# Identity matmuls on TensorE in the waits ahead of the dense stretches of a mixture-of-experts, attention, mixture-of-experts kernel

## The chip, the cores and the metric

The kernel runs on the 8 cores of one Trainium2 chip (two dies of four cores). No core exchanges data with another. The metric is device time in microseconds of the slowest core; the time of the kernel before is the median of three runs.

## The reference

```
x: (4, 1024, 128) float32
x = x + 0.5 * ffn(layernorm(x))
x = x + attention(layernorm(x))       # 16 heads of 64, rotary, softmax, output projection
x = x + 0.5 * ffn(layernorm(x))       # same weights as the first

ffn(x):
    scores = sigmoid(x @ gate_w.T)                # 64 experts
    pick 4 of 8 groups (sum of each group's two best), then the 8 best experts
    w = 2.5 * picked scores / their sum           # 0 for experts not picked
    y = sum over all 64 experts e of w[:, e] * (silu(x @ We_gate[e]) * (x @ We_up[e])) @ We_down[e]
    return y + shared expert (same form, no weight)
```

All 64 experts (inner width 64) are computed densely for every token and weighted, most of them by zero.

## The kernel before

Each core owns 512 tokens of one of the four sequences; two cores share a sequence. The program has three stages, each a block of five engine programs (TensorE, VectorE or DVE, ScalarE or ACT, GpSimd or POOL, SyncE or SP for DMAs), and each block starts when the one before has ended on all engines of the core. The first feed-forward stage (`ffn_stage` with 8 tiles of 128 tokens, `subs` = 2 blocks of 512) computes all 1024 tokens of the sequence on both of its cores, since attention needs keys and values of all of them. The attention stage computes queries for the core's own 512 tokens. The second feed-forward stage has 4 tiles, `subs` = 1.

Products are made nearly exact in float32 by splitting each operand into a high and a low part (type fp32r): one product is three matmuls of 512 columns (`split_product`, lines 498, 499, 500 in the profile). Experts go in 32 pairs, and the shared expert as one more item. An item `k` is one pair and one block of 512 tokens: a gate product, an up product, a matmul that spreads the routing weights over the rows (`route`, line 528, for the first pairs only; the others get theirs by DMA), and a down product that accumulates into a bank of `y_ps`. Lines 268, 274, 330, 357, 394, 411, 415 and 418 are the elementwise steps of an item on the other engines.

A feed-forward stage goes as follows on TensorE:

1. It waits for the identity matrix (`ident_in`, which only the first stage loads, line 204), then for `xn_ready`, the normalised tokens from VectorE, and transposes them (`transposes`, line 494) into `turn_ps`, which is `y_ps` by another name.
2. When the high and low parts of the transposed tokens (`xt_evac`) and of the gate weights (`gw_split`, split on GpSimd after the `const_in` DMAs) are there, it computes the router's scores (lines 553 to 555, matmuls of 64 columns).
3. It computes gate and up of the first `loose` items (9 or 10), which need no routing weights; this is the first dense stretch. In that time VectorE picks the experts.
4. It transposes the routing weights (line 494 again, now from `ffn_tmp`) into `logit_ps`, and waits for `cwt_evac`, `cw_copied` and `selected`, while ACT and DVE copy and split them.
5. It runs the rest: for each item gate, route, up, and the down product of the item three places back. This is the second and long dense stretch, with a tail of transposes (line 583).

The attention stage starts with the transposes of the normalised tokens (line 1096) into `max_ps`, then projections (lines 1109 to 1111), values (lines 1123 to 1125), scores and so on, in an order written out by hand over steps `g`. `misc` is one PSUM bank, written by lines 1156 (turned maxima) and 1202 (softmax sums). Output products (line 1216) and the value bias (line 1131) are float32 matmuls, which the profile shows as two instructions each; all transposes are one instruction each.

On ACT, the copies of the projections (`raw_rows`, line 893) are queued behind line 927, which waits for the attention stage's constants.

Of the kernel before, what the change touches and what calls it, by code (L numbers as in the profile page):

```python
# [19 lines left out]
P = 128  # L20
# [35 lines left out]
def layernorm(dve, nc, x, scratch, xn, stat, seq, var_ready, std_ready, xn_ready, evacuate):  # L56

    n = x.shape[1]
    var, rstd, scr = (stat[:, i, 0:n] for i in range(3))
    flat = scratch.rearrange("p n d -> p (n d)")  # L60
    parts = flat[:, 0:6 * n].rearrange("p (n s) -> p n s", s=6)
    mean_var = flat[:, 6 * n:8 * n].rearrange("p (n s) -> p n s", s=2)
    for i in range(n):
        last = nc.vector.bn_stats(parts[:, i, :], x[:, i, :])
    seq(last)
    for i in range(n):
        last = nc.vector.bn_aggr(mean_var[:, i, :], parts[:, i, :])
    seq(last)
    nc.vector.tensor_scalar(var, mean_var[:, :, 1], EPS, None, ALU.add).then_inc(var_ready, 1)

    dve.wait_ge(std_ready, 1)
    seq(nc.vector.reciprocal(rstd, scr))
    seq(nc.vector.tensor_tensor(scr, rstd, rstd, ALU.mult))
    seq(nc.vector.tensor_tensor(scr, scr, var, ALU.mult))
    seq(nc.vector.tensor_scalar(scr, scr, -0.5, 1.5, ALU.mult, ALU.add))
    seq(nc.vector.tensor_tensor(rstd, rstd, scr, ALU.mult))
    for i in range(n):
        last = nc.vector.tensor_scalar(xn[:, i, :], x[:, i, :], mean_var[:, i, 0:1], rstd[:, i:i + 1],
                                       ALU.subtract, ALU.mult)
        if i % BLOCK == BLOCK - 1:  # L80
            last.then_inc(xn_ready, 1)
    for g in range(n // BLOCK):
        evacuate(g)


def ffn_stage(nc, sem_of, name, x_sb, w_lo, ident, ident_in, dram, cw_dram, tiles, split, load_x, store_x):

    subs = tiles // BLOCK
# [5 lines left out]
    with ExitStack() as ctx:  # L94
# [6 lines left out]
        bank = [ctx.enter_context(nc.psum_tensor(f"{name}_bank{i}", [P, BANK], F32)) for i in range(8)]  # L101
# [91 lines left out]
        turn_ps, logit_ps = y_ps, cwb_ps  # L193
# [175 lines left out]
        def _(dve):  # L369
# [11 lines left out]
            def x_low(g):  # L381
                dve.wait_ge(xt_hi, g + 1)
                nc.vector.tensor_tensor(x_lo[:, cols_of(g)], turn_ps[g][:], x_hi[:, cols_of(g)].bitcast(F32),
                                        ALU.subtract).then_inc(xt_evac, 1)

            layernorm(dve, nc, x_sb[:, 0:tiles, :], scores, xn, stat, seq, var_ready, std_ready, xn_ready, x_low)
            dve.wait_ge(const_in, 48)

# [102 lines left out]
        def _(pe):  # L491
            def transposes(dst, src, g, done):
                for i in range(BLOCK):
                    last = nc.tensor.transpose(dst[g][:, i * P:(i + 1) * P], src[:, BLOCK * g + i, :], ident[:])
                last.then_inc(done, 1)
# [46 lines left out]
                              first=n == SHARED, last=n == PAIRS - 1, skip_group_check=True).then_inc(down_done, 1)  # L542

            pe.wait_ge(ident_in, 16)
            for g in range(subs):
                pe.wait_ge(xn_ready, g + 1)
                transposes(turn_ps, xn, g, xt_done)
# [15 lines left out]
            for g in range(subs):  # L563
                pe.wait_ge(cw_ready, g + 1)
                transposes(logit_ps, tmp, g, cwt_done)
            pe.wait_ge(cwt_evac, subs)
            pe.wait_ge(cw_copied, subs)
            pe.wait_ge(selected, 1)
# [55 lines left out]
def attention_stage(nc, sem_of, name, x_sb, ident, dram, rden_dram):  # L624

    with ExitStack() as ctx:
# [6 lines left out]
        def ps(n, shape):  # L633
            return ctx.enter_context(nc.psum_tensor(f"{name}_{n}", shape, F32))
# [3 lines left out]
        o_ps, misc, proj, turned = ps("o_ps", [P, BANK]), ps("misc", [P, BANK]), ps("proj", [P, BANK]), ps("turned", [P, BANK])  # L638
# [309 lines left out]
        def _(dve):  # L948
# [8 lines left out]
            def x_low(g):  # L957
                dve.wait_ge(xt_hi, g + 1)
                nc.vector.tensor_tensor(x_lo[:, half_cols(g)], max_ps[:, g, :], x_hi[:, half_cols(g)].bitcast(F32),
                                        ALU.subtract).then_inc(xt_evac, 1)  # L960

            layernorm(dve, nc, x_sb[:], tmp, xn, stat, seq, var_ready, std_ready, xn_ready, x_low)

            def values_out(v):
# [119 lines left out]
        def _(pe):  # L1084
            misc_reads = []

            def take_misc(read, count):
# [2 lines left out]
                    pe.wait_ge(*misc_reads[-1])  # L1090
                misc_reads.append((read, count))

            for g in range(KH):
                pe.wait_ge(xn_ready, g + 1)
                for i in range(BLOCK):
                    last = nc.tensor.transpose(max_ps[:, g, i * P:(i + 1) * P], xn[:, BLOCK * g + i, :], ident[:])
                last.then_inc(xt_done, 1)
# [234 lines left out]
```

## Time and profile before

| | |
|---|---|
| median of 3 runs | 528.04 us (526.82 to 528.38) |
| the profiled execution | 527.88 us |
| span of its slowest core (core 0) | 526.1 us |
| spans of the 8 cores | 521.2 to 526.1 us |
| TensorE busy, core 0 | 467.4 us (89%) |
| VectorE busy | 367.3 us (70%) |
| ScalarE busy | 286.8 us (55%) |
| GpSimd busy | 264.1 us (50%) |
| mean granted TensorE clock, cores 0 to 7 | 0.936 to 0.949 |

All times in the profile are counted from the start of the core's span. TensorE's granted clock has two levels here, 1.00 (2.4 GHz) and 0.50 (1.2 GHz); a stretch that mixes them shows a value between. The column reads 1.00 from the span's start until the first change that the profiler recorded, whatever the level was; the durations of equal matmuls tell it there. The busy time of TensorE sums pipelined matmuls, so that a busy TensorE is not one at its peak.

### The profile page before, as it was taken

Reading aid. Unit: us, or ns where it says so; the run is one execution under the profiler, and the core shown is the slowest. Engines: PE = TensorE matmul, PEld = TensorE weight load, DVE = VectorE, ACT = ScalarE, POOL = GpSimd, SP = SyncE. Lnnn points to the kernel's source line nnn. Section 1 sums busy time; section 2 is a strip of 40 time slices with the busy share of each in tenths; the row PEclk is TensorE's granted clock in tenths of the full one; section 3 lists DMA queues with packets and bytes.
Section 4 is the critical chain, followed back from the end, with each engine's and each line's share of the span. In section 5 each row is a group of like instructions: output and inputs, shape, how many; then the busy total and the mean of one; then the engine's idle time right before and its main releaser. Section 6 shows DMA issues by size and latency. Waiting matters only on the chain. (4 is left out here: it accounts for less than half of the span.)

```text
span 526.1 us, 7104 instructions; the slowest of 8 cores (521.2 to 526.1 us)
## 1 busy us (share of the span) xinstructions
PE 467.4 (89%) x2191; PEld 303.1 (58%) x2191; DVE 367.3 (70%) x616; ACT 286.8 (55%) x467; POOL 264.1 (50%) x193
## 2 busy tenths in 40 slices
PE   1979999999999378699999999999999928799995
PEld 1857788888886265344444444444445416588883
DVE  4587987777776638879788878787851364378663
ACT  3684666666654434255555655555443225867772
POOL 1348766666664311338475656656371201456653
PEclk9997999999999669589999999999999965999998
DMA  6208356765440621220212212111010017097610
GB/s 170 63 15 196 108 151 182 170 166 154 128 110 1 182 55 40 50 51 20 52 44 49 56 35 61 31 51 41 22 22 0 22 29 219 10 208 241 162 47 21
DMA packets 31077, 45.17 MB, mean 86 GB/s; under 512 B 9344, under 2 KB 20608, under 8 KB 30912
## 3 DMA queue, kind: packets, MB, share of 16 engines
q1 hardware_dynamic: 31040, 44.72, 33.1%
q8 instruction: 18, 0.29, 0.3%
q14 instruction: 19, 0.16, 0.1%
HBM read 37.70 MB, written 0.68 MB: 73 GB/s over the span
## 5 line engine op out<-in xcount | busy, mean ns | idle before, releaser
L274 POOL TENSOR_TENSOR ffn_h_lo<-ffn_h,ffn_h_hi 128x512 fp32r<-128x512 f32 x62 | 80.1, 1293 | 63.1 <-ACT ffn_h_hi L330 63.1
L906 ACT ACTIVATE attn_p<-attn_st 128x1024 f32<-128x1024 f32 x64 | 65.5, 1023 | 56.6 <-PE attn_st L1180 55.1
L1006 DVE TENSOR_REDUCE attn_mx<-attn_max 128x2 f32<-128x1024 f32 x60 | 73.1, 1219 | 32.7 <-PE attn_max L1148 32.7
L498 PE MATMUL ffn_bank<-ffn_x_hi,ffn_w_hi 128*128 128x512 f32 x192 | 77.6, 404 | 0.0
L499 PE MATMUL ffn_bank<-ffn_x_hi,w_lo 128*128 128x512 f32 x192 | 77.5, 403 | 0.0
L500 PE MATMUL ffn_bank<-ffn_x_lo,ffn_w_hi 128*128 128x512 f32 x192 | 76.3, 397 | 0.0
L415 DVE TENSOR_TENSOR ffn_sgc<-ffn_bank,ffn_cw_wide 128x512 f32<-128x512 f32 x72 | 49.7, 690 | 32.6 <-ACT ffn_bank L357 32.0
L330 ACT ACTIVATE ffn_h_hi<-ffn_h 128x512 fp32r<-128x512 f32 x96 | 60.0, 625 | 17.1 <-DVE ffn_h L418 11.9
L357 ACT ACTIVATE ffn_bank<-ffn_bank 128x512 f32<-128x512 f32 x72 | 41.9, 582 | 50.0 <-PE ffn_bank L500 49.8
L1190 PE MATMUL attn_o_ps<-attn_p,attn_vp 128*64 128x512 f32 x256 | 69.0, 618 | 0.1
L828 POOL TENSOR_TENSOR attn_acc_p<-attn_acc_p,attn_p 128x1024 f32<-128x1024 f32 x22 | 58.3, 2649 | 11.1 <-ACT attn_p L906 10.7
L418 DVE TENSOR_TENSOR ffn_h<-ffn_sgc,ffn_bank 128x512 f32<-128x512 f32 x80 | 55.0, 687 | 2.9 <-PE ffn_bank L500 0.2
L817 POOL TENSOR_TENSOR attn_t<-attn_t,attn_rope 128x512 f32<-128x512 f32 x24 | 35.0, 1458 | 38.4 <-DMA attn_t<-attn_t 38.3
L261 POOL TENSOR_TENSOR w_lo<-ffn_raw,ffn_w_hi 128x384 fp32r<-128x384 f32 x32 | 33.7, 1059 | 18.6 <-ACT ffn_w_hi L307 18.6
L500 PEld LDWEIGHTS ffn_bank<-ffn_x_lo,ffn_w_hi 128*128 128x128 f32 x192 | 37.4, 195 | 8.9
L498 PEld LDWEIGHTS ffn_bank<-ffn_x_hi,ffn_w_hi 128*128 128x128 f32 x192 | 37.0, 193 | 8.8 <-issue 0.2
L499 PEld LDWEIGHTS ffn_bank<-ffn_x_hi,w_lo 128*128 128x128 f32 x192 | 37.0, 193 | 8.3
L498 PE MATMUL ffn_bank<-ffn_h_hi,ffn_w_hi 128*128 128x512 f32 x96 | 38.4, 400 | 3.1 <-POOL ffn_h_lo L274 3.1
L825 POOL TENSOR_TENSOR attn_acc_p<-attn_p 128x1024 f32<-128x1024 f32 x8 | 19.0, 2381 | 40.5 <-PE attn_misc L1202 38.6
L499 PE MATMUL ffn_bank<-ffn_h_hi,w_lo 128*128 128x512 f32 x96 | 38.0, 396 | 0.0
L500 PE MATMUL ffn_bank<-ffn_h_lo,ffn_w_hi 128*128 128x512 f32 x96 | 37.5, 391 | 0.0
L1172 PEld LDWEIGHTS attn_st<-attn_q_hi,attn_k_hi 64*128 64x128 f32 x128 | 12.1, 186 | 43.9 <-issue 23.4
(193 smaller groups left out, 859.4 us busy)
## 6 DMA issues: line engine op xcount, KB each, us to landing
ffn_cw_wide<-routing SPq DMA_DIRECT2D x72, 256.0 KB, 4.1
ffn_raw<-in_w_pairs SPq DMA_DIRECT2D x64, 192.0 KB, 6.9
attn_t<-attn_t SPq DMA_DIRECT2D x96, 64.0 KB, 2.0
attn_rden<-softmax_sums SPq DMA_DIRECT2D x14, 128.0 KB, 3.3
attn_w_raw<-in_w_kq SPq DMA_DIRECT2D x8, 128.0 KB, 2.6
attn_rope<-in_rope SPq DMA_DIRECT2D x1, 1024.0 KB, 7.1
x_sb<-in_x SPq DMA_DIRECT2D x2, 256.0 KB, 3.6
attn_p<-in_w_v SPq DMA_DIRECT2D x1, 512.0 KB, 4.7
```

What stands on the lines that cost most here:

```text
L274: nc.gpsimd.tensor_tensor(h_lo[:, i % H_RING, :], h[:, i % H_RING, :], h_hi[:, i % H_RING, :].bitcast(F32), ALU.subtract).then_inc(lo_done, 1)
L330: nc.scalar.activation(h_hi[:, i % H_RING, :], src, ACT.Copy).then_inc(hi_done, 1)
L357: nc.scalar.activation(dst, gate_ps[k % 2][:], ACT.Silu).then_inc(silu_done, 1)
L415: nc.vector.tensor_tensor(sgc[:, b, :], silu, factor, ALU.mult).then_inc(t_done, 1)
L418: nc.vector.tensor_tensor(h[:, i % H_RING, :], sgc[:, b, :], up_ps[b][:], ALU.mult).then_inc(h_done, 1)
L498: nc.tensor.matmul(out, hi, mov_hi, start=first, stop=False, **kw)
L499: nc.tensor.matmul(out, lo, mov_hi, start=False, stop=False, **kw)
L500: return nc.tensor.matmul(out, hi, mov_lo, start=False, stop=last, **kw)
L828: nc.gpsimd.tensor_tensor(acc_p[:], acc_p[:], slot(U, kb), ALU.add).then_inc(sum_pool, 1)
L906: nc.scalar.activation(p[:, g % RING, :, :], st[:], ACT.Exp, scale=HD ** -0.5).then_inc(exp_done, 1)
L1006: nc.vector.tensor_reduce(mx[:, qt, :, kh], max_out(U, n)[:], AX.X, ALU.max).then_inc(max_read, 1)
L1190: last = nc.tensor.matmul(o_ps[i * HD:(i + 1) * HD, :], vp[:, kb, at:at + HD], p[:, g % RING, i, :], start=(kb == 0), stop=(kb == KB - 1))
```

## The change

A helper `keep_busy` issues `n` float32 matmuls of the 128x128 identity by itself, 128 columns each, into a bank that nothing reads before it is written anew. It carries no wait and no semaphore. It is called at five places in the run of the program: in both feed-forward stages before the transposes of the tokens (8 matmuls in the first, 9 in the second) and after the transposes of the routing weights (7 and 10), and once at the head of the attention stage's TensorE program (12).

```diff
+WARM_FIRST, WARM_ROUTE, WARM_ATTENTION = (9, 8), (10, 7), 12
+
+
+def keep_busy(nc, bank, ident, n):
+
+    for _ in range(n):
+        nc.tensor.matmul(bank[:, 0:P], ident[:], ident[:], start=True, stop=True)
...
             pe.wait_ge(ident_in, 16)
+            keep_busy(nc, turn_ps[0], ident, WARM_FIRST[subs - 1])
             for g in range(subs):
                 pe.wait_ge(xn_ready, g + 1)
                 transposes(turn_ps, xn, g, xt_done)
...
                 pe.wait_ge(cw_ready, g + 1)
                 transposes(logit_ps, tmp, g, cwt_done)
+            keep_busy(nc, turn_ps[0], ident, WARM_ROUTE[subs - 1])
             pe.wait_ge(cwt_evac, subs)
             pe.wait_ge(cw_copied, subs)
             pe.wait_ge(selected, 1)
...
+            keep_busy(nc, misc, ident, WARM_ATTENTION)
             for g in range(KH):
                 pe.wait_ge(xn_ready, g + 1)
```

## Rows read from the trace of the kernel before

**Rows 1.** Cores: span and mean granted clock of the slowest.

```profile
core 0: 526.1 us, clock 0.936
```

**Rows 2.** Stretches of core 0: from:to, length, busy time (instructions) by engine, PEclk, DMA share, GB/s.

```profile
38.00:46.00 8.00, 7.01 (x17) 4.83 (x18) 5.75 (x8) 3.08 (x6) 7.20 (x6) 0.57 0.66 164
175.00:193.00 18.00, 9.99 (x28) 7.14 (x29) 7.16 (x27) 7.96 (x13) 5.06 (x4) 0.53 0.59 162
424.00:446.00 22.00, 11.61 (x38) 9.36 (x39) 11.32 (x58) 9.54 (x16) 1.99 (x4) 0.53 0.50 148
458.00:463.00 5.00, 4.72 (x14) 3.73 (x15) 4.29 (x8) 2.65 (x5) 0.00 (x0) 0.66 0.37 89
```

**Rows 3.** Timeline of core 0, first stage's start: start, duration, engine, line, operation.

```profile
10.21 2.25 PE L494 MATMUL ffn_bank<-ident,ffn_kept_sg 128*128 128x128 f32 x8 [10.21 <-DVE ffn_kept_sg L78]
...
12.79 0.39 PE L553 MATMUL ffn_bank<-ffn_gw_hi,ffn_x_hi 128*128 128x64 f32 x1 [0.34 <-DVE ffn_x_lo L383]
...
17.91 0.77 PE L498 MATMUL ffn_bank<-ffn_x_hi,ffn_sh_hi 128*128 128x512 f32 x1
...
21.47 0.44 PE L500 MATMUL ffn_bank<-ffn_x_lo,ffn_sh_hi 128*128 128x512 f32 x1
```

**Rows 4.** The instructions of the tile `ident` on core 0: its DMA.

```profile
L204 SPq DMA_DIRECT2D ident<-in_ident x1: 504/504/504, 1.8 to 1.8; - x1
...
DMA to landing us min/median/max: 4.3/4.3/4.3
```

**Rows 5.** Timeline of core 0: float32 matmuls of 128 columns, two instructions each.

```profile
192.86 1.95 PE L1131 MATMUL attn_max<-attn_wo,attn_p 128*128 128x128 f32 x16
...
425.08 0.80 PE L1216 MATMUL attn_turned<-attn_wo,attn_o_t 128*128 128x128 f32 x2 [0.71 <-DVE attn_o_t L1048]
```

**Rows 6.** Timeline of core 0 around the first routing wait, and this stage's last transposes.

```profile
35.64 0.66 PE L494 MATMUL ffn_bank<-ident,ffn_tmp 128*128 128x128 f32 x4 [0.96 <-DVE ffn_tmp L469]
...
37.99 0.69 PE L528 MATMUL ffn_bank<-ffn_cw,ffn_select 128*128 128x512 f32 x2 [1.69 <-DVE ffn_cw L474]
...
171.78 0.66 PE L583 MATMUL ffn_bank<-ident,ffn_y_t 128*128 128x128 f32 x4 [0.25 <-ACT ffn_y_t L366]
```

**Rows 7.** Core 6, the same places: a stretch and two rows of its timeline.

```profile
34.00:48.00 14.00, 9.24 (x40) 6.44 (x39) 10.56 (x14) 8.90 (x18) 12.41 (x10) 1.00 0.45 95
...
38.50 0.71 PE L528 MATMUL ffn_bank<-ffn_cw,ffn_select 128*128 128x512 f32 x2 [1.69 <-DVE ffn_cw L474]
...
171.76 0.66 PE L583 MATMUL ffn_bank<-ident,ffn_y_t 128*128 128x128 f32 x4 [0.25 <-ACT ffn_y_t L366]
```

**Rows 8.** Timeline of core 0, start of the attention stage.

```profile
178.51 1.11 PE L1096 MATMUL attn_max<-ident,attn_o_t 128*128 128x128 f32 x4 [6.08 <-DVE attn_o_t L78]
...
186.04 0.67 ACT L893 ACTIVATE attn_t<-attn_proj,attn_qk_bias 128x512 f32<-128x512 f32 x1
```

**Rows 9.** Timeline of core 0, start of the second feed-forward stage.

```profile
426.47 1.28 ACT L299 ACT_TABLE_LOAD   x1 [8.29 <-PEq L626]
...
430.54 1.09 PE L494 MATMUL ffn_bank<-ident,ffn_kept_sg 128*128 128x128 f32 x4 [4.66 <-DVE ffn_kept_sg L78]
...
436.64 0.42 PE L553 MATMUL ffn_bank<-ffn_gw_hi,ffn_x_hi 128*128 128x64 f32 x1 [5.01 <-POOL ffn_gw_lo L253]
```

**Rows 10.** Timeline of core 0 around the second routing wait, and the last transposes.

```profile
454.44 0.60 PE L494 MATMUL ffn_bank<-ident,ffn_tmp 128*128 128x128 f32 x4
...
458.28 1.09 PE L528 MATMUL ffn_bank<-ffn_cw,ffn_select 128*128 128x512 f32 x2 [3.25 <-DVE ffn_cw L474]
...
521.98 0.66 PE L583 MATMUL ffn_bank<-ident,ffn_y_t 128*128 128x128 f32 x4 [0.69 <-ACT ffn_y_t L366]
```

**Rows 11.** Core 4, second routing wait and end: a stretch and timeline rows.

```profile
452.00:461.00 9.00, 7.23 (x20) 5.71 (x21) 6.03 (x9) 4.73 (x9) 1.49 (x2) 0.62 0.48 104
...
453.77 1.22 PE L528 MATMUL ffn_bank<-ffn_cw,ffn_select 128*128 128x512 f32 x2 [3.27 <-DVE ffn_cw L474]
...
518.56 0.66 PE L583 MATMUL ffn_bank<-ident,ffn_y_t 128*128 128x128 f32 x4 [0.69 <-ACT ffn_y_t L366]
```

## The prediction

> **What bounds the kernel now.** I read the list of cores first [rows 1]: the eight cores do not talk to each other, so the time is that of the slowest, core 0 with a span of 526.1 us. The profiled execution's own time is 527.88 us, so 1.8 us lie around the span, and it is 0.2 us below the median of 528.04 us. TensorE is busy 89% of this span and the chain of waits runs mostly through its matmuls in the feed-forward stages. So a gain has to come out of TensorE's dense stretches or of what it waits for between them.
>
> Next I read TensorE's granted clock by stretches [rows 2]. With the levels 1.00 and 0.50, a stretch of 8 us at a mean of 0.57 was low for 8 x 0.43 / 0.5 = 6.9 us. In the same way the clock was low for 16.9 us in 175 to 193, 20.7 us in 424 to 446, and 3.4 us in 458 to 463. Each of these begins in or just behind a wait of TensorE, and the dense work behind it starts at half rate. At the very start the same is seen from durations alone [rows 3]: a 512-column matmul takes 0.77 us at 17.91 and 0.44 us from 21.47.
>
> The change puts work into five such waits. For each the reader should ask three things: whether the clock is still full when the wait begins, what TensorE does between the added work and the dense stretch, and whether that stretch sets the end.
>
> **The price of one added matmul.** The trace has no identity product, but it has float32 matmuls of 128x128 weights by 128 columns, two instructions each [rows 5]: 8 matmuls (16 instructions) took 1.95 us at the full clock, 0.244 us each. At the low clock I take twice that, 0.49 us. The nearest rows on the other side are the transposes at the low clock, 4 instructions in 1.09 us [rows 9], or 0.55 us for two, and a single float32 matmul standing alone at 425.08, which took 0.80 us [rows 5]. I choose 0.49 since the added ones run back to back. The bound below is the full-clock price, 0.244 us.
>
> **Start of the first stage, 8 matmuls.** The identity is issued at 1.8 and lands 4.3 us later, at 6.1 [rows 4]. The clock is low, so the eight end at 6.1 + 8 x 0.49 = 10.0 us. The transposes behind them, which wait for VectorE, start at 10.21 [rows 3]. Cost 0, with 0.2 us to spare; at 0.55 each it is 0.3 us late, at 0.80 each 2.3 us. What is queued behind is the transposes, then the scores, then the whole routing chain on VectorE, so lateness here goes to the end. The gain: between 12.79 and 17.91 TensorE runs 64-column score matmuls without a gap, and this did not bring the full clock; it came only after 3.6 us of 512-column matmuls [rows 3]. I read from it that a short run of 128-column matmuls, followed by transposes and those scores, does not bring it either. Gain 0. Bounds: from +0.3 (late) to the halved scores, (17.91 - 12.79) / 2 = 2.6 us, since the routing chain starts from them. A faster first dense stretch alone gives nothing there, because the transposes at its end already wait for VectorE's chain.
>
> The Trainium skill, "TensorE: Matmul & The Clock Gate", Part 1, says that the default state is throttled and that activity releases the throttle; taken plainly, the eight matmuls are activity and would release it, which speaks for the 2.6 us. Taken by the row of the scores they would not. I keep the row, and this rule is a rival below.
>
> **First routing wait, 7 matmuls.** Here the clock is still full when the wait begins. TensorE sits idle 1.69 us between its transposes and 37.99 [rows 6], waiting for VectorE's `cw`. Seven at 0.244 us are 1.71 us: they just fill it, cost 0 (up to 0.2 us if they run a little long). What holds the clock I judge from core 6, whose clock stayed at 1.00 from 34 to 48 through the same wait [rows 7]: it had the same idle stretch, only the moment was another. So the drop on core 0 was a near thing, and filling the wait should prevent it. What that is worth I can read directly. From the first line 528 to the last transposes core 0 took 171.78 - 37.99 = 133.8 us with 6.9 us of low clock [rows 2, 6], core 6 took 171.76 - 38.50 = 133.3 us with none [rows 7]. The gain is therefore 0.5 us, not half of 6.9 (3.4 us, the upper bound), because in this stretch TensorE waits anyway for the first hidden products of GpSimd and VectorE. Lower bound 0.
>
> **Start of the attention stage, 12 matmuls.** TensorE is idle for 6.08 us before 178.51 [rows 8]. Twelve take 2.9 us at the full clock, 5.9 at the low one: covered, or late by what the block's start takes away from those 6.08, under 1 us. This lateness has a cover: ACT takes the first projection (line 893) only at 186.04, 7.5 us after the transposes start [rows 8], as it is queued behind a wait for constants. The same cover swallows the gain. Transposes and the first projection may run at the full clock, but then TensorE waits again until 186, and I expect the clock low in the dense stretch behind, as before. Gain 0, cost 0; if the cover went, up to 1 us.
>
> **Start of the second feed-forward stage, 9 matmuls.** The block starts at about 426.5; 9 x 0.49 = 4.4 us end at 430.9, and the transposes were at 430.54 [rows 9]: late by 0.4 us (3.2 at 0.80 each). On core 0 it is hidden, for the scores start only at 436.64, after 5.01 us of waiting for the gate weights' DMA and their split [rows 9]. In these 5 us TensorE does nothing, so whatever clock the nine brought should be gone, and the low stretch of 20.7 us [rows 2] stays but for its head. Gain 0, cost 0. On cores whose constants land earlier it is a loss of 0.4 us, but those are the short ones (down to 521.2 us).
>
> **Second routing wait, 10 matmuls.** The clock is full at 454.44, TensorE is idle for 3.25 us before 458.28 [rows 10], and ten take 2.4 us: cost 0. The clock was low for 3.4 us behind it [rows 2]. Upper bound of the gain: half of it, 1.7 us; lower bound 0. Between them I use core 4, where it was low for 9 x 0.38 / 0.5 = 6.8 us [rows 11]: 518.56 - 453.77 = 64.8 us from the first line 528 to the last transposes, against 521.98 - 458.28 = 63.7 us on core 0 [rows 10]. So 3.4 us more of the low clock cost 1.1 us, and I take that for core 0's 3.4 us as well. Core 4 would save 2.2 us.
>
> **The sum** for core 0: 0 + 0.5 + 0 + 0 + 1.1 = 1.6 us, a span of 524.5 us. With the 1.8 us around it that is 526.3 us, and 526.4 us on the scale of the median. A slowest core whose second wait is like core 4's would save a microsecond more; I put 0.3 us for that and predict **526.1 us**.
>
> **The rivals.** (a) The starts count too, chance 0.12: the eight matmuls bring the full clock and the scores run in half the time, 526.1 - 2.6 = 523.5 us. For it: nothing in the trace excludes that float32 products of 128 columns count where 64-column scores did not. Against it: those scores [rows 3]; and it must happen on every core that would otherwise be slowest. The rule of the Trainium skill named above speaks for it. (b) The change does not do what it says, chance 0.22: identity products do not hold the clock through the waits, or it falls a few microseconds later, or the other engines take the gain. Then 528.0 us, at best 527.3. For it: core 6's small difference of 0.5 us. Against it: core 4's 1.1 us. (c) The bursts overrun, chance 0.10, the one that ends on the other side: at 0.80 us each the first burst ends at 6.1 + 6.4 = 12.5, 2.3 us late, so 526.1 + 2.3 = 528.4, and 530.0 if the clock gives nothing back. It starts to cost above (10.21 - 6.1) / 8 = 0.51 us each, and outweighs the gain above 0.51 + 1.6 / 8 = 0.71 us each. My own case has 0.56, with a range of 525.2 to 527.2 us.
>
> **How the numbers follow.** A change within 0.3% (1.6 us, 526.4 to 529.6) is about what a measurement of this kernel can't tell from none. Of my case two thirds lie below 526.4, with (a) that makes 0.50 faster; one third, all of (b) and half of (c) stay within, 0.44; slower is 0.06, from the worse half of (c). The range reaches to (a) and to the milder side of (c): 523.6 to 528.6 us.
>
> **What would show it.** Right: PEclk at 1.00 behind both routing waits (38 to 46 and 458 to 463 on core 0), 16 new instructions at about 0.24 us apart ending before the transposes at 10.2, no change of the low stretches at 181 to 193 and 432 to 446, and on every core 133.3 us and about 62.6 us from the first line 528 to the last transposes of the two feed-forward stages. Wrong: scores that take half of their 5.1 us, which is (a); transposes that start after 10.5 on core 0, which is (c); or a low clock behind the filled waits, which is (b).

## The result and the profile after

| | before | after |
|---|---|---|
| median of 12 runs each | 528.11 us | 525.41 us |
| ratio, 95% interval | | 0.9955 (0.9943 to 0.9967) |
| profiled execution | 527.88 us | 524.83 us |
| spans of the 8 cores in it | 521.2 to 526.1 us | 514.7 to 523.0 us |

The kernel became faster by 0.45%, or 2.4 us by the ratio. 526.1 us was predicted. Disturbed executions, which last 539 us and more here and in the experiments, are left out of the ratios.

The slowest core is now core 4. First its stretches (from:to, length, busy time and count for PE, PEld, DVE, ACT and POOL, granted clock, DMA share, GB/s), around the two routing waits:

```profile
38.00:46.00 8.00, 5.60 (x27) 3.80 (x26) 5.12 (x6) 4.25 (x9) 7.59 (x7) 1.00 0.45 94
```

```profile
455.00:463.00 8.00, 6.71 (x29) 5.01 (x29) 6.59 (x11) 5.62 (x11) 1.67 (x2) 1.00 0.47 109
```

The clock is full behind both waits, where [rows 2] had 0.57 and 0.66. The two stretches around the starts of the other stages answer to the middle two of [rows 2], which had 0.53 each:

```profile
175.00:193.00 18.00, 10.34 (x46) 7.81 (x45) 7.48 (x32) 7.85 (x14) 5.47 (x7) 0.72 0.51 166
```

```profile
425.00:446.00 21.00, 16.30 (x67) 13.68 (x67) 13.03 (x68) 11.97 (x22) 2.00 (x4) 0.76 0.51 156
```

They still hold low stretches, only shorter. On core 0 itself, which [rows 2] are of, the second of them was low for 13.6 us (22 x 0.31 / 0.5) in place of 20.7:

```profile
424.00:446.00 22.00, 17.97 (x69) 15.25 (x70) 13.75 (x71) 12.34 (x22) 1.99 (x4) 0.69 0.45 149
```

Next the timeline of core 4 at the five places; line 92 is the added matmul, two instructions each. Lines 503, 563, 507, 537 and 594 were 494, 553, 498, 528 and 583.

```profile
6.21 3.78 PE L92 MATMUL ffn_bank<-ident 128*128 128x128 f32 x16 [6.21 <-DMA ident<-in_ident]
11.39 2.14 PE L503 MATMUL ffn_bank<-ident,ffn_kept_sg 128*128 128x128 f32 x8 [1.41 <-DVE ffn_kept_sg L78]
14.01 0.39 PE L563 MATMUL ffn_bank<-ffn_gw_hi,ffn_x_hi 128*128 128x64 f32 x1 [0.48 <-DVE ffn_x_lo L392]
...
19.12 0.77 PE L507 MATMUL ffn_bank<-ffn_x_hi,ffn_sh_hi 128*128 128x512 f32 x1
...
37.00 0.66 PE L503 MATMUL ffn_bank<-ident,ffn_tmp 128*128 128x128 f32 x4 [0.87 <-DVE ffn_tmp L478]
37.49 1.73 PE L92 MATMUL ffn_bank<-ident 128*128 128x128 f32 x14
39.35 0.70 PE L537 MATMUL ffn_bank<-ffn_cw,ffn_select 128*128 128x512 f32 x2
...
172.61 0.66 PE L594 MATMUL ffn_bank<-ident,ffn_y_t 128*128 128x128 f32 x4 [0.25 <-ACT ffn_y_t L375]
...
427.11 3.52 PE L92 MATMUL ffn_bank<-ident 128*128 128x128 f32 x18 [0.63 <-PEq L637]
431.05 0.73 PE L503 MATMUL ffn_bank<-ident,ffn_kept_sg 128*128 128x128 f32 x4 [0.42 <-DVE ffn_kept_sg L78]
434.73 0.42 PE L563 MATMUL ffn_bank<-ffn_gw_hi,ffn_x_hi 128*128 128x64 f32 x1 [2.95 <-POOL ffn_gw_lo L262]
...
452.82 2.40 PE L92 MATMUL ffn_bank<-ident 128*128 128x128 f32 x20
456.23 0.73 PE L537 MATMUL ffn_bank<-ffn_cw,ffn_select 128*128 128x512 f32 x2 [1.01 <-DVE ffn_cw L483]
...
518.91 0.66 PE L594 MATMUL ffn_bank<-ident,ffn_y_t 128*128 128x128 f32 x4 [0.69 <-ACT ffn_y_t L375]
```

The first burst (3.78 us) ends at 9.99 and the transposes follow at 11.39. The burst in the first routing wait ends at 39.2 and the route matmul starts at 39.35, 2.35 us behind the transposes, exactly as before (37.99 - 35.64 in [rows 6]). The second routing burst leaves 1.01 us free. From the first line 537 to the last line 594 it is 172.61 - 39.35 = 133.3 us and 518.91 - 456.23 = 62.7 us; before, core 0 had 133.8 and 63.7 us [rows 6, 10], and core 4 itself 134.6 and 64.8 us [rows 11]. Of core 4 before, for the first stage:

```profile
37.39 0.71 PE L528 MATMUL ffn_bank<-ffn_cw,ffn_select 128*128 128x512 f32 x2 [1.69 <-DVE ffn_cw L474]
...
39.76 0.63 PE L499 MATMUL ffn_bank<-ffn_x_hi,w_lo 128*128 128x512 f32 x1
...
171.95 0.66 PE L583 MATMUL ffn_bank<-ident,ffn_y_t 128*128 128x128 f32 x4 [0.25 <-ACT ffn_y_t L366]
```

The low duration of 0.63 us in the second row shows that the low clock has begun: by the trace's record 2.3 us behind the route matmul. In the changed kernel the scores of the first stage still take 5.1 us on this core (14.01 to 19.12).

Core 1, the shortest, shows what the slowest does not:

```profile
5.79 3.78 PE L92 MATMUL ffn_bank<-ident 128*128 128x128 f32 x16 [5.79 <-DMA ident<-in_ident]
9.62 0.76 PE L503 MATMUL ffn_bank<-ident,ffn_kept_sg 128*128 128x128 f32 x4
10.65 0.66 PE L503 MATMUL ffn_bank<-ident,ffn_kept_sg 128*128 128x128 f32 x4 [0.27 <-DVE ffn_kept_sg L78]
11.88 0.27 PE L563 MATMUL ffn_bank<-ffn_gw_hi,ffn_x_hi 128*128 128x64 f32 x1 [0.58 <-DVE ffn_x_lo L392]
...
15.72 0.77 PE L507 MATMUL ffn_bank<-ffn_x_hi,ffn_sh_hi 128*128 128x512 f32 x1
```

Here the burst did bring the full clock: a score matmul lasts 0.27 us in place of 0.39, and all scores take 3.8 us in place of 5.1. Then the clock fell again, for the first 512-column matmul has its low duration of 0.77 us. On cores 5 and 7 too the scores of the first stage were faster (4.8 and 4.1 us), and in the second stage a score matmul lasts 0.27 us on five cores; on all of these the clock fell again within a few microseconds.

### The profile page after: what moved, and what is told of

The parts are those of the page before. It is cut to its first block and busy times, and to the rows that moved or that the text cites. A ratio compares the mean times of both kernels' runs of the same rounds, so it can differ in the third digit from the quotient of the medians.

```text
span 523.0 us, 7286 instructions; the slowest of 8 cores (514.7 to 523.0 us)
## 1 busy us (share of the span) xinstructions
PE 476.5 (91%) x2283; PEld 312.8 (60%) x2283; DVE 367.2 (70%) x616; ACT 287.5 (55%) x467; POOL 266.3 (51%) x193
## 5 line engine op out<-in xcount | busy, mean ns | idle before, releaser
L828 POOL TENSOR_TENSOR attn_t<-attn_t,attn_rope 128x512 f32<-128x512 f32 x24 | 36.2, 1508 | 34.6 <-DMA attn_t<-attn_t 34.4
L836 POOL TENSOR_TENSOR attn_acc_p<-attn_p 128x1024 f32<-128x1024 f32 x8 | 19.0, 2380 | 41.0 <-PE attn_misc L1214 39.2
```

## The experiments

All ratios are to the kernel before, run on the same chip. The first four experiments below shared one chip and its runs of the kernel before, the next four another, and the last ran by itself.

**Only the routing bursts.**

```diff
-WARM_FIRST, WARM_ROUTE, WARM_ATTENTION = (9, 8), (10, 7), 12
+WARM_FIRST, WARM_ROUTE, WARM_ATTENTION = (0, 0), (10, 7), 0
```

> Only the two bursts in the routing waits are kept (10 and 7 matmuls), the three at the stages' starts are left out. My theory, that these two carry the gain of the slowest core: from the first route matmul to the last transposes 133.3 us in the first stage and 62.7 us in the second on every core, full clock behind both waits, and a ratio to the kernel before of 0.996 to 0.997 (1.6 to 2.1 us). The rival, that the starts carry it (their bursts did bring the full clock on some cores of the changed kernel): ratio 0.998 or more.

Measured: 525.32 us, ratio 0.9941 (0.9922 to 0.9960). On all eight cores it is 133.2 to 133.3 us and 62.7 us, and the clock is full behind both waits. Its slowest core, core 5:

```profile
455.00:463.00 8.00, 6.71 (x31) 5.11 (x30) 6.24 (x10) 5.64 (x12) 1.27 (x2) 1.00 0.38 84
38.00:46.00 8.00, 5.60 (x31) 4.20 (x30) 5.07 (x7) 4.31 (x9) 8.00 (x7) 1.00 0.42 110
```

These two bursts alone give as much as the whole change. The gain, 3.1 us (2.1 to 4.1), is somewhat more than I expected. The stages account for 1.5 us on core 0 of before, but for 3.4 us on its core 4: 134.6 - 133.3 and 64.8 - 62.7. What it comes to for the slowest core can be estimated: take from every core what its two stretches last above 133.3 and 62.7 us, and see which core is then the slowest. That brings the slowest span down by 1.5 us in the profile before, and by 2.4 and 2.7 us in the two profiles further down whose routing waits are unfilled too (only the starts; only the attention stage).

**Only the bursts at the starts of the feed-forward stages.**

```diff
+WARM_FIRST, WARM_ROUTE, WARM_ATTENTION = (9, 8), (0, 0), 0
```

> Only the two bursts at the starts of the feed-forward stages are kept (8 and 9 matmuls). My theory: on cores where the clock rises during the burst the scores run faster, and those cores end 2 to 3 us earlier, but a core where it doesn't sets the time, so the ratio is 0.998 to 1.000. The rival, that the starts carry the gain of the whole change: ratio 0.997 or less, with the slowest core among those whose scores ran faster.

Measured: 527.49 us, ratio 0.9981 (0.9964 to 0.9999). The scores of the first stage took 3.1 to 4.3 us on cores 0, 2 and 5 and 5.1 us on the others; those three had spans of 519.4, 520.0 and 521.9 us. The slowest, core 3 (525.4 us), was not among them, and had the low clock behind its first routing wait again:

```profile
38.00:46.00 8.00, 4.47 (x15) 2.78 (x14) 4.96 (x7) 4.25 (x9) 8.00 (x7) 0.78 0.34 74
```

So the starts' bursts work on some cores, and of that the time, which is the slowest core's, gained 1.0 us (0.1 to 1.9).

**Transposes in place of matmuls in the routing waits.**

```diff
+WARM_FIRST, WARM_ROUTE, WARM_ATTENTION = (0, 0), (20, 14), 0
...
-            keep_busy(nc, turn_ps[0], ident, WARM_ROUTE[subs - 1])
+            for _ in range(WARM_ROUTE[subs - 1]):
+                nc.tensor.transpose(turn_ps[0][:, 0:P], ident[:], ident[:])
```

> As the kernel with only the routing bursts, but each burst is made of twice as many transposes of the identity (20 and 14, one instruction each, so that the instructions are equal in number) in place of matmuls. If transposes don't count as activity for the clock: it is low behind both waits on most cores, as in the kernel before, 63.6 to 64.9 us from the first route matmul to the last transposes of the second stage, ratio 0.999 to 1.001. If they hold it like matmuls: 62.7 us, 133.3 us and the ratio of the kernel with only the routing bursts, 0.996 to 0.997.

Measured: 525.79 us, ratio 0.9960 (0.9937 to 0.9983); 133.2 to 133.3 us and 62.6 to 62.7 us on all cores. Core 0, timeline (line 577 is the burst) and stretch:

```profile
451.25 2.35 PE L577 MATMUL ffn_bank<-ident 128*128 128x128 f32 x20
454.66 0.73 PE L537 MATMUL ffn_bank<-ffn_cw,ffn_select 128*128 128x512 f32 x2 [1.06 <-DVE ffn_cw L483]
```

```profile
454.00:463.00 9.00, 8.06 (x34) 6.24 (x35) 8.06 (x13) 5.72 (x11) 2.74 (x3) 1.00 0.48 95
```

Twenty transposes in 2.35 us kept the full clock as ten float32 matmuls did in 2.40 us. The Trainium skill, "TensorE: Matmul & The Clock Gate", Part 4, says that a transpose doesn't count as a busy TensorE in the same way and that the full clock doesn't engage for it. This trace does not bear that out for keeping a full clock; whether transposes bring one from the low level wasn't tried.

**The routing bursts doubled.**

```diff
+WARM_FIRST, WARM_ROUTE, WARM_ATTENTION = (0, 0), (20, 14), 0
```

> As the kernel with only the routing bursts, but with 20 and 14 identity matmuls in them. It prices one of them where the wait no longer covers it. At 0.244 us each the first burst takes 3.4 us in a wait of 1.7 and the second 4.9 in a wait of 3.3, so that the first route matmul comes 1.7 and 1.6 us later behind the transposes than before, and the ratio is 0.997 + 3.3/528, or 1.003. At 0.21 us each: 1.2 and 0.9 us later, ratio 1.001. If a late start here is made up for by other engines that were behind anyway, the delay is seen at the first route matmul but the ratio stays at 0.997.

Measured: 525.95 us, ratio 0.9957 (0.9936 to 0.9978), not 1.003. Core 0:

```profile
35.84 0.66 PE L503 MATMUL ffn_bank<-ident,ffn_tmp 128*128 128x128 f32 x4 [0.91 <-DVE ffn_tmp L478]
36.33 3.29 PE L92 MATMUL ffn_bank<-ident 128*128 128x128 f32 x28
39.38 0.70 PE L537 MATMUL ffn_bank<-ffn_cw,ffn_select 128*128 128x512 f32 x2
...
171.45 0.66 PE L594 MATMUL ffn_bank<-ident,ffn_y_t 128*128 128x128 f32 x4 [0.25 <-ACT ffn_y_t L375]
...
449.81 4.63 PE L92 MATMUL ffn_bank<-ident 128*128 128x128 f32 x40
454.19 0.71 PE L537 MATMUL ffn_bank<-ffn_cw,ffn_select 128*128 128x512 f32 x2
...
516.45 0.66 PE L594 MATMUL ffn_bank<-ident,ffn_y_t 128*128 128x128 f32 x4 [0.69 <-ACT ffn_y_t L375]
```

Forty instructions in 4.63 us, the last of them 0.27 us long, are 0.112 us apart: 0.224 us for one matmul. The first route matmul comes 39.38 - 35.84 = 3.5 us behind the transposes, 1.2 us later than with 7, but the stretch behind it is 132.1 us, shorter by the same 1.2. This wait has slack, since TensorE waits behind the route matmul for VectorE's first products anyway: on core 0 0.65 and 1.62 us with 7 matmuls, and 0 and 1.32 us with 14. In the second stage it comes 1.0 us later and the stretch is 62.3 us, shorter by 0.45: half is made up.

**Only the burst of the attention stage.**

```diff
+WARM_FIRST, WARM_ROUTE, WARM_ATTENTION = (0, 0), (0, 0), 12
```

> Only the burst of 12 at the head of the attention stage. My theory, by the prediction's own step: the clock falls later (the low stretch around 180 to 192 us is some 3 us shorter), but ACT takes the first projection only at about 186, and the time doesn't change: 253 us from the last transposes of the first stage to the last output product, as before, ratio 0.999 to 1.001. The rival, that this burst carries part of the gain: 252 us or less, ratio 0.998 or less.

Measured: 527.91 us, ratio 1.0000 (0.9984 to 1.0015). The slowest core, core 7, stretch and ScalarE's timeline (line 904 was 893):

```profile
175.00:193.00 18.00, 9.87 (x44) 7.52 (x44) 7.81 (x33) 8.44 (x13) 4.77 (x8) 0.66 0.57 152
```

```profile
187.49 1.05 ACT L938 ACTIVATE attn_p<-attn_v_bias 128x1024 f32<-128x1024 f32 x1 [4.44 <-DMA attn_wo<-in_wo]
188.45 0.67 ACT L904 ACTIVATE attn_t<-attn_proj,attn_qk_bias 128x512 f32<-128x512 f32 x1
```

The mean clock of the stretch rose from 0.53, which this core had before as core 0 had [rows 2], to 0.66, and nothing came of it: ScalarE waited 4.44 us for a DMA before it took the projection.

**A longer burst at the first start.**

```diff
+WARM_FIRST, WARM_ROUTE, WARM_ATTENTION = (9, 12), (10, 7), 12
```

> The whole change, with 12 in place of 8 matmuls at the start of the first stage. The burst then lasts 12 x 0.448 = 5.4 us at the low clock, from about 6.1 to 11.5. If a longer burst brings the full clock more surely: the scores (5.12 us at the low clock) take 2.6 to 4 us on more than the three of eight cores of the changed kernel, and the slowest core gains up to 2 us, less what the burst delays the transposes where the tokens are ready before 11.5: ratio 0.992 to 0.995. If it only delays: transposes up to 1.3 us later on the cores that had them at 10 us, no more cores with fast scores, ratio 0.996 to 0.998.

Measured: 524.33 us, ratio 0.9926 (0.9903 to 0.9949). On all eight cores the scores took 2.7 to 3.6 us, none 5.1. Core 1:

```profile
6.15 4.36 PE L92 MATMUL ffn_bank<-ident 128*128 128x128 f32 x24 [6.15 <-DMA ident<-in_ident]
...
12.56 0.27 PE L563 MATMUL ffn_bank<-ffn_gw_hi,ffn_x_hi 128*128 128x64 f32 x1
...
15.30 0.47 PE L507 MATMUL ffn_bank<-ffn_x_hi,ffn_sh_hi 128*128 128x512 f32 x1
```

Twelve low-clock matmuls would last 5.4 us; these lasted 4.36, since the clock rose on the way. The slowest core, core 3 (523.5 us), shows that the filled routing wait of the second stage is not proof against everything:

```profile
455.13 0.72 PE L537 MATMUL ffn_bank<-ffn_cw,ffn_select 128*128 128x512 f32 x2 [1.33 <-DVE ffn_cw L483]
```

```profile
456.00:460.00 4.00, 3.81 (x11) 2.69 (x10) 3.75 (x6) 2.50 (x5) 0.00 (x0) 0.61 0.41 100
```

In the 1.33 us that the burst left open, and a short wait behind it, the clock fell once more, and it took this core 64.2 us to the last transposes in place of 62.7. So did core 7. Core 6 took 64.3 us as well, but at the full clock: 21 us behind its route matmul TensorE waited for a product of GpSimd, and why that was late is open.

```profile
472.59 0.47 PE L507 MATMUL ffn_bank<-ffn_h_hi,ffn_w_hi 128*128 128x512 f32 x1 [1.35 <-POOL ffn_h_lo L283]
```

**The wait ahead of the second stage's scores filled.**

```diff
+WARM_SCORES = 8
...
+            if subs == 1:
+                keep_busy(nc, gate_ps[0], ident, WARM_SCORES)
             pe.wait_ge(gw_split, 2)
```

> The whole change, plus 8 identity matmuls in the second feed-forward stage between the transposes and the wait for the gate weights, where the slow cores sit idle 3 to 5 us for a DMA. My theory, that the starts gave the slowest core nothing because the clock was lost again in this idle time: now the scores take 1.3 instead of 2.55 us there too and the first dense stretch starts at the full clock, 1.5 to 3 us less on the slowest core, ratio 0.990 to 0.993. The rival, that this stretch is set by ScalarE's copies and not by the clock, or that the filling delays the scores as much as it speeds them: ratio 0.995 to 0.997 as without it.

Measured: 523.78 us, ratio 0.9917 (0.9898 to 0.9936). Core 2, whose constants were late; line 93 is the burst, 504 the transposes, 566 the scores and 508 the first dense stretch:

```profile
429.89 0.63 PE L504 MATMUL ffn_bank<-ident,ffn_kept_sg 128*128 128x128 f32 x4
430.36 1.95 PE L93 MATMUL ffn_bank<-ident 128*128 128x128 f32 x16
433.67 0.30 PE L566 MATMUL ffn_bank<-ffn_gw_hi,ffn_x_hi 128*128 128x64 f32 x1 [1.37 <-POOL ffn_gw_lo L263]
...
435.20 0.50 PE L508 MATMUL ffn_bank<-ffn_x_hi,ffn_sh_hi 128*128 128x512 f32 x1
```

```profile
433.60:448.00 14.40, 14.10 (x65) 10.97 (x66) 8.29 (x46) 13.26 (x28) 5.21 (x6) 1.00 0.53 168
```

The scores take 1.5 us though they wait for the DMA, against 2.6 on core 4 of the changed kernel, and the dense stretch is at the full clock throughout. This is the wait in which the start's burst was lost. Eight matmuls fill only 1.95 us of it, though, and on the slowest core, core 0 (522.5 us), the DMA was later still:

```profile
436.09 0.30 PE L566 MATMUL ffn_bank<-ffn_gw_hi,ffn_x_hi 128*128 128x64 f32 x1 [3.33 <-POOL ffn_gw_lo L263]
...
437.69 0.77 PE L508 MATMUL ffn_bank<-ffn_x_hi,ffn_sh_hi 128*128 128x512 f32 x1
```

Its scores were fast (1.6 us), but the clock fell while they ran, and the dense stretch began at the low one.

**The waits of the attention stage's prologue filled.**

```diff
+WARM_PROJECT, WARM_MAX = 8, 3
...
                 last.then_inc(max_done, 1)
+                if U == 0 and 0 < n < PAIRS_MAX - 1:
+                    keep_busy(nc, misc, ident, WARM_MAX)
...
                 if item_at(g) is not None:
                     project(*item_at(g))
+                    if g == FIRST:
+                        keep_busy(nc, misc, ident, WARM_PROJECT)
```

> The whole change, plus identity matmuls in the waits of the attention stage's prologue: 8 behind the first projection, and 3 behind each of six of the first unit's eight maximum products, between which TensorE waits for VectorE's reduction. If the low clock in 182 to 192 us and in 209 to 226 us costs time: both stretches are mostly full, and the stage takes 250 to 252 us from the last transposes of the first stage to the last output product, against 253, ratio 0.990 to 0.994. If these stretches are set by the constants' DMA and by VectorE's reductions: 253 us as before and ratio 0.995 to 0.997, or more if the added matmuls push the reductions back.

Measured: 524.06 us, ratio 0.9923 (0.9901 to 0.9946). From the last transposes of the first stage to the last output product it is 250.0 to 252.9 us, 251.3 on the mean of the cores, against 252.6 before and 253.4 in the changed kernel. Core 4, the stretch with both formerly low parts:

```profile
183.00:226.00 43.00, 36.29 (x181) 26.76 (x183) 31.00 (x40) 15.58 (x25) 9.71 (x9) 0.92 0.23 65
```

and the same core of the changed kernel:

```profile
183.00:226.00 43.00, 32.83 (x115) 21.94 (x116) 29.42 (x39) 15.37 (x26) 11.52 (x9) 0.67 0.21 57
```

**All three together.** The edit is the sum of the last three.

> The whole change with all three additions: 12 matmuls at the first start, 8 ahead of the second stage's scores, and those in the waits of the attention stage's prologue. If the three add up, as they lie in different stages: each took 1.1 to 1.7 us off the changed kernel's 525.4, so about 521.5 us, ratio 0.986 to 0.989. If the time stays with whichever core has the latest DMA and the rest is scatter: 523 us, ratio 0.990 to 0.992.

Measured: 520.79 us, ratio 0.9871 (0.9850 to 0.9891), 6.8 us less than before; this is the fastest version, and it beats both kernels. Its slowest core (the others took 513.3 to 517.5 us):

```profile
core 0: 519.0 us, clock 0.968
```

The three additions add up: 525.41 less 1.1, 1.6 and 1.4 us would be 521.3. Taken one by one they are less sure than their sum. The interval of the second (0.9898 to 0.9936) lies clear of that of the change (0.9943 to 0.9967), those of the other two touch it, and the attention stage, 251.3 us with its waits filled, took 251.9 us here.

## Why the prediction was right, and where it was not

**The routing waits: right in mechanism, and in size for core 0.** The prediction read a worth of 0.5 and 1.1 us for core 0 from cores that differed in their time at the low clock, and forecast 133.3 and about 62.6 us for every core. Measured were 133.1 to 133.3 and, but for two cores that are taken up below, 62.6 to 62.7 us. That it is the clock shows in how the second stage's stretch goes with it: before, 63.6 to 63.7 us on the three cores with 3.4 us of low clock behind the wait (core 0 among them) and 64.6 to 65.0 us on the five with 6.8 us; with none, 62.7 us. The upper bounds (half of the low time, 3.4 and 1.7 us) would have been far too high for core 0. The bursts cost nothing, as said; the kernel with doubled bursts adds that even an overrun of 1.2 us in the first stage would have been free.

The 0.5 us of the first stage was core 0's alone. Behind the first wait four cores of before had the low clock for 6.8 us, and it cost 0.5 us on core 0 but 1.0 to 1.3 us on cores 3, 4 and 7 (134.3 to 134.6 us); where it was low for 3.4 us, it cost nothing (133.3 us). What went with the cost is when the 6.8 us began: 0.6 us behind the route matmul on core 0, and 1.7 to 2.3 us behind it on the other three. On two cores of the experiments with unfilled waits they began 0.3 to 0.4 us ahead of it and cost 0.1 us. This fits the slack of 1.2 us that the doubled bursts showed right behind the route matmul: there TensorE waits for VectorE anyway. No run moved the low stretch on purpose, so it is argued and not shown.

**The price: too high by a tenth.** 0.49 us was taken at the low clock and 0.244 at the full one. Sixteen instructions in 3.78 us, the last 0.42 long, are 0.224 us apart, so 0.448 us each; at the full clock it is 0.224. The burst of nine at the second start, for which 0.4 us of lateness was allowed, was not late: the transposes stand 5.1 us behind the last output product on core 4 (431.05 - 425.99), against 5.2 us on that core before. It lasted 3.52 us and not 9 x 0.49 = 4.4, partly for the price and partly because the clock was still full for its first 0.7 us.

**The starts: the step that failed.** "I read from it that a short run of 128-column matmuls, followed by transposes and those scores, does not bring it either. Gain 0." The inference from 64-column scores to 128-column float32 products was wrong. On three of eight cores the eight matmuls brought the full clock, and with twelve it was all eight. (In the experiments that have the same eight it was three, three and one.) In the kernels without a burst there the scores took 5.1 us on every core. For the slowest core the 0 held in the profile, because eight were too few there; for the time as measured, the starts alone gave 0.9981 (0.9964 to 0.9999), about 1 us. The rule of the Trainium skill that activity releases the throttle ("TensorE: Matmul & The Clock Gate", Part 1) was nearer to it than the row I preferred. Rival (a), which had 0.12, was therefore true in its mechanism, but not in its size: with eight matmuls the scores took 3.1 us at best (core 2 of the kernel with the starts alone) and not the 2.6 us of half the time, and not on every core; with twelve, which brought them to 2.7 us on five cores, the time fell by 1.1 us more and not by 2.6.

**The second start: right for the slow cores, wrong for the others.** "Whatever clock the nine brought should be gone" holds on core 4: 2.95 us of waiting and then scores at their low duration of 0.42 us. On core 1, with its constants early, a score matmul lasted 0.27 us. The low stretches here, forecast to stay but for their head, went from 20.7 to 13.6 us on core 0. The experiment that filled the wait took another 1.6 us off, so the wait was what kept the burst from working on the slow cores.

**The attention stage: right.** ScalarE's wait for constants swallows it, 1.0000 (0.9984 to 1.0015). On core 0 of the changed kernel the low clock began at 181.8 in place of 175.2 us and ended at 192.1 as before, as forecast for 181 to 193. That the low clock in the prologue costs something when its dense parts are reached was seen only by filling the waits there.

**The sum.** 1.6 us by stages, 0.3 more for the choice of core: 1.9 to 2.0 us against 2.4 (1.7 to 3.0) measured. Two terms can hold the difference, and it isn't shown which does. The starts were put at 0 and measured 1.0 us (0.1 to 1.9) alone. The routing waits were put at 1.9 us with the choice of core and measured 3.1 us (2.1 to 4.1) alone; the estimate from the spans above gives 1.5 to 2.7 us for them. The range held, but that the mean came so near is in part luck: the 1.6 us are those of a core on which the first wait was cheap.

## What to carry to other kernels

Filling a wait of TensorE with idle matmuls pays only if the filling reaches up to the dense work: a burst ahead of another wait is lost again. Price such a change from cores of the same program whose clock happened to differ, and from several of them, not from half of the low time: 6.8 us of low clock in one stage cost 0.1, 0.5 or 1.3 us, by when they began. Where the slowest core sets the time, a burst must be long enough to work on every core; here 8 matmuls worked on one to three cores of eight, 12 on all eight.

## What the runs showed of the hardware

A third level of the clock, 0.81, appears in the changed kernel and in none of the cores of the profile before. Core 2 after, in the second stage's routing wait:

```profile
452.00:454.60 2.60, 2.20 (x17) 1.99 (x15) 0.66 (x1) 2.60 (x5) 0.00 (x0) 0.81 0.00 0
```

On cores 2 and 3 a stretch of 15 us at this level reached into the last dense stretch, and they took 63.4 and 63.6 us in place of 62.7: 0.7 to 0.9 us of the gain went there. Cores 4 to 7 had it for 3.5 to 6 us at a time. None of the nine experiments' profiles shows it on any core. The Trainium skill, "TensorE: Matmul & The Clock Gate", Part 1, tells of a current limiter that takes a die to 13/16, which is 0.81; the level agrees. That section has it on the whole die, and for as long as three of its cores run dense matmuls. This trace does not bear that out: cores 0 and 1 had none of it, the others 3.5 to 15 us at a time, and TensorE was at 1.00 for most of the span on all eight cores. That the bursts brought it is not shown, and one thing speaks against it: the kernel with all fillings issues more of them and had none of it.
